# Low parts of four weight chunks, made by GpSimd in six pieces between expert tiles

## The chip, the cores and the metric

The kernel runs on one core of a Trainium2 chip. The metric is the device time of one execution in microseconds. The engines are TensorE (PE; PEld is its weight load), VectorE (DVE), ScalarE (ACT), GpSimd (POOL) and SyncE (SP), which issues most of the DMAs. Each engine runs its own instructions in program order, and they meet only at semaphores.

## The reference

Two transformer layers with cross attention act on x of shape (8, 256, 256), in float32:

```python
x = x + tanh(g_xattn[0]) * xattn0(layernorm(x), ctx)
x = x + tanh(g_ffn[0]) * (moe(layernorm(x)) + shared_expert(layernorm(x)))   # 8 experts, top 2
x = x + tanh(g_xattn[1]) * xattn1(layernorm(x), ctx, lens)
x = x + tanh(g_ffn[1]) * swiglu(layernorm(x))       # hidden size 1024
```

The change concerns the weights of the last line (gate, up and down, 256 by 1024 each) and the time at which they are prepared, which is during the mixture of experts of the second line.

## The kernel before, in words

**Split weights.** The shared expert and the last feed-forward stage multiply in three passes over values that are split in two: a high part, the value rounded to the type `F32R`, and a low part, the value less its high part. The weights of the last stage come in eight chunks (`NC1` is 8) of 128 partitions by `CHUNK` = 768 columns, 384 KB each. A chunk goes three steps. SyncE loads it to `stage[:, 0]`, one buffer for all chunks (`weights_in`, L361 to L366). ScalarE copies it, rounded, to `w_hi[c]` (`split1`, L1176 to L1178). GpSimd subtracts `w_hi[c]` from the stage and writes `w_lo[c]` (`split1`, L2008 to L2010). The semaphores are `w1_in`, `w1_hi` and `w1_lo`. The next chunk's load waits for `w1_lo`, as it overwrites the stage. Only the last stage, from some 394 us on, reads the parts.

**Expert tiles.** The tokens' rows are scattered by expert to a table in memory, `slots_x`, and this table is worked off in `FIT` = 39 tiles of 128 rows. SyncE loads the rows two tiles at a time to a ring of eight, `x_in` (`slots_in`, L351 to L359). Per tile `i` TensorE transposes the rows (`slot_turn`, L834), multiplies by the gate and up weights of the tile's expert (`expert_in`, four matmuls, L850), transposes the hidden rows (`unit_turn`, L863), and multiplies by the down weights (`expert_out`, L872 and L873). The tiles overlap. TensorE's order in step `i` is

```python
expert_in(i)
unit_turn(i - 1)      # waits for h_e of tile i - 1
slot_turn(i + 2)
expert_out(i - 2)
```

ScalarE's order in step `i` is `s_e` of tile `i` (silu, L1257), `xe` of tile `i + 2` (the transposed rows out of PSUM, L1251), in steps 2, 10, 18 and 26 `w_hi` of chunk 0, 1, 2 or 3 (L1178), and `y_e` of tile `i - 2` (the result times its routing weight, L1264). VectorE's order is `hx` of tile `i - 1` (L1780), `weight` and `target` of tile `i` (L1766, L1767; one column each), and `h_e` of tile `i` (L1774). GpSimd scatters the result of each tile to memory, by one indirect DMA (`rows_out`, L2061), and after the tiles 2, 10, 18 and 26 it subtracts a whole chunk:

```python
for i in range(FIT):
    rows_out(i)
    if i % 8 == 2 and i // 8 < NC1 // 2:
        split1(i // 8)
```

**SyncE's queue.** Chunk 0 is loaded ahead of the tiles. After the loads of the tile pairs 7, 11 and 15 (tiles 14 and 15, 22 and 23, 30 and 31) SyncE issues the chunks 1, 2 and 3, and after the last pair chunk 4. Chunks 4 to 7 are split in the attention stage that follows, by `step_c`, with one GpSimd operation each.

Of the kernel before, what the change touches and what calls it, by code (L numbers as in the profile page):

```python
# [27 lines left out]
F32 = mybir.dt.float32  # L28
# [3 lines left out]
ALU = mybir.AluOpType  # L32
# [25 lines left out]
NC1 = HID1 // P  # L58
# [3 lines left out]
RMS_SCALE = 1 / 16  # L62
CHUNK = 6 * P
EARLY = NT // 4
LASTC = (NCS - 1) * CHUNK
WSH = LASTC + 4 * P
C_ID, C_HM, C_VM, C_NH, C_W8, C_LE, C_RE, C_RQ, C_R0 = 0, 128, 136, 392, 396, 404, 408, 412, 416
# [3 lines left out]
def wait(eng, sem, n):  # L71

    if isinstance(n, int) and n <= 0:
        return
    eng.wait_ge(sem, n)


def build(nc, x, ctx_v, ctx_t, xw_kv, xw_qo, rw, moe_w, ffn_w, bias_kv, bias_qo, gx, gf, consts, sel, out):
    first = [-(-nc.sbuf_base // 32) * 32]

    def sb(name, shape, dt=F32, at=None):

        cur = first if at is None else at
        size = 4
        for s in shape[1:]:
            size *= s
        h = nc.alloc_sbuf_tensor_at(name, list(shape), dt, offset=cur[0])
        cur[0] += -(-size // 32) * 32
        assert cur[0] <= nc.sbuf_top, (name, cur)
        return h  # L90

    with ExitStack() as es:
# [7 lines left out]
        stage = sb("stage", [P, 2, CHUNK])  # L100
# [117 lines left out]
        w_hi = [sb(f"w_hi{c}", [P, CHUNK], F32R, rf if c < NC1 // 2 else rg) for c in range(NC1)]  # L218
        w_lo = [sb(f"w_lo{c}", [P, CHUNK], F32R, rf if c < NC1 // 2 else rg) for c in range(NC1)]
# [27 lines left out]
        def done(name):  # L247
            if name not in S:
                S[name] = es.enter_context(nc.semaphore(name))
            return S[name]  # L250
# [50 lines left out]
        def _(sp):  # L301
# [11 lines left out]
            for u in range(2):  # L313
                at = (FIRST + u) * CHUNK
# [9 lines left out]
            for n in range(2, NCS):  # L324
                u, at = n % 2, (FIRST + n) * CHUNK
# [35 lines left out]
            def weights_in(c):  # L361

                if c == 0:
                    sp.wait_ge(done("w0_lo0"), NCS // 2)
                wait(sp, done("w1_lo"), c)
                sp.dma_start(stage[:, 0], ffn_w[:, c * CHUNK:(c + 1) * CHUNK]).then_inc(done("w1_in"), 16)  # L366

            weights_in(0)
            for m in range(PAIRS):
                slots_in(m)  # L370
# [30 lines left out]
        def split_matmul(pe, dst, w_h, w_l, m_h, m_l, first, last):  # L401

            pe.matmul(dst, w_h, m_h, start=first, stop=False)  # L403
            pe.matmul(dst, w_h, m_l, start=False, stop=False)  # L404
            return pe.matmul(dst, w_l, m_h, start=False, stop=last)  # L405

        def back(c, ring, chunks):

            if c >= ring:
                return ring  # L410
            return c + chunks - max(k for k in range(chunks) if k % ring == c % ring)

        def weights(kind, kk):

            at = {"gate": 0, "up": 2 * P, "down": 4 * P}[kind] + kk * P
            return slice(at, at + P)

        def pe_front(pe, ph, g, bk):

            p = ph["name"]  # L420
            for f in range(2):
                wait(pe, done(p + "xn"), GT * (g + 1))
                if f == 0:
                    wait(pe, done(p + "x"), 2 * (g - 1))
                wait(pe, done(p + "xtl"), 2 * g + f)
                for t in range(GT):
                    mm = pe.transpose(bk[:, t * P:(t + 1) * P], f_xnb[:, t, f * P:(f + 1) * P], ident)
                mm.then_inc(done(p + "xt_ps"), 1)
                yield

        def pe_down(pe, ph, g, c, n):

            p = ph["name"]
            wait(pe, done(p + "hlo"), n + 1)
            for f in range(2):
                if c == 0:
                    wait(pe, done(p + "y"), 2 * g)
                w = weights("down", f)
                mm = split_matmul(pe, bank[5 + f][:, :], w_hi[c][:, w], w_lo[c][:, w], h_hi[:, c % 3, :], h_lo[:, c % 3, :],
                                  c == 0, c == ph["chunks"] - 1)  # L440
            mm.then_inc(done(p + "dn"), 1)

        def pe_tail(pe, ph, g, q, bk=bank[7]):

            p = ph["name"]
            wait(pe, done(p + "y"), 2 * (g + 1))
            if q == 1 and bk is bank[7]:
                wait(pe, done(p + "x"), 2 * g + 1)
            for t in range(2):
                for f in range(2):  # L450
                    mm = pe.transpose(bk[:, t * D + f * P:t * D + (f + 1) * P],
                                      y_t[:, f, (2 * q + t) * P:(2 * q + t + 1) * P], ident)
            mm.then_inc(done(p + "yt_ps"), 1)

        def pe_ffn(pe, ph, after):

            p, nch = ph["name"], ph["chunks"]

            def group(g, prev, nxt, split, after):
                front = pe_front(pe, ph, g + 1, bank[7]) if nxt else None  # L460
                for c in range(nch):
                    n = g * nch + c
                    if c == 0:
                        wait(pe, done(p + "xtl"), 2 * (g + 1))
                    if split:
                        wait(pe, done("w1_lo"), c + 1)
                    for kind, bk, freed in (("gate", bank[c % 2], "silu"), ("up", bank[2 + c % 2], "t")):
                        wait(pe, done(p + freed), n - back(c, 2, nch) + 1)
                        for kk in range(2):
                            w = weights(kind, kk)  # L470
                            mm = split_matmul(pe, bk[:, :], w_hi[c][:, w], w_lo[c][:, w],
                                              f_xt[:, g % 2, 0, kk, :], f_xt[:, g % 2, 1, kk, :], kk == 0, kk == 1)
                        mm.then_inc(done(p + kind + "_ps"), 1)
                    if c >= 2:
                        pe_down(pe, ph, g, c - 2, n - 2)
                    elif prev:
                        pe_down(pe, ph, g - 1, nch - 2 + c, n - 2)
                    if prev and c in ph["tail_at"]:
                        if c == ph["tail_at"][0]:

                            wait(pe, done(p + "xtl"), 2 * (g + 1))
                        pe_tail(pe, ph, g - 1, ph["tail_at"].index(c))
                    if nxt and c in ph["front_at"]:
                        next(front)
                    if c in after:
                        after[c]()

            group(0, False, True, True, after.get("first", {}))
            with pe.Fori(1, NG - 1) as g:
                group(g, True, True, False, {})  # L490
            group(NG - 1, True, False, False, after)
            for c in (nch - 2, nch - 1):
                pe_down(pe, ph, NG - 1, c, (NG - 1) * nch + c)


        def shared_weights(kind, kk, c):
# [3 lines left out]
            else:  # L500
                at = LASTC + {"both": 0, "down": 2 * P}[kind] + kk * P
            return slice(at, at + P)
# [491 lines left out]
        def act_split0(act, n):  # L994
# [4 lines left out]
            else:  # L999
                act.activation(both_units(ws_hi), both_raw(), ACT.Copy).then_inc(done("w0_hi"), 1)  # L1000
                act.activation(ws_hi[:, LASTC + 2 * P:], stage[:, 1, 4 * P:], ACT.Copy).then_inc(done("w0_hi"), 1)

# [39 lines left out]
        def both_units(t):  # L1042

            return t[:, LASTC:LASTC + 2 * P].rearrange("p (q k j) -> p q k j", q=2, k=2)

        def both_raw():

            return stage[:, 1, 0:4 * P].rearrange("p (k q j) -> p q k j", k=2, q=2)[:, :, :, 0:FS % P]
# [324 lines left out]
        def dve_split0(dve, n):  # L1373
# [5 lines left out]
            else:  # L1379
                at = slice(LASTC + 2 * P, WSH)  # L1380
                dve.wait_ge(done("w0_hi"), n + 2)
# [551 lines left out]
        def _(pool):  # L1933
# [71 lines left out]
                wait(pool, done("c_exp"), 2 * b)  # L2005
                power(pool, c_ss[:], c_ve[:], c_rq[:], rmsq_eps, b + 1, "c_rq")

            def split1(c):  # L2008
                pool.wait_ge(done("w1_hi"), c + 1)
                pool.tensor_tensor(w_lo[c][:], stage[:, 0], w_hi[c][:].bitcast(F32), ALU.subtract).then_inc(done("w1_lo"), 1)  # L2010

            def step_c(i, front=True, pre=True, out=True):
                if front:
# [43 lines left out]
            def rows_out(i):  # L2057

                pool.wait_ge(done("e_y"), i + 1)
                pool.wait_ge(done("e_to"), 2 * (i + 1))  # L2060
                pool.indirect_dma_start(out=rows_y, out_offset=bass.IndirectOffsetOnAxis(ap=target[:, i:i + 1], axis=0),  # L2061
                                        in_=y_e[:, i % 4, :], in_offset=None).then_inc(done(f"rows_y{i % 4}"), 16)
# [16 lines left out]

            for i in range(FIT):  # L2080
                rows_out(i)
                if i % 8 == 2 and i // 8 < NC1 // 2:
                    split1(i // 8)
            for r in range(4):
                pool.wait_ge(done(f"rows_y{r}"), 16 * ((FIT - r + 3) // 4))
            pool.wait_ge(done("b_x"), 8)
# [98 lines left out]
```

## Time and profile before

| what | us |
|---|---|
| median of 3 runs | 545.55 |
| lowest, highest run | 544.24, 548.22 |
| profiled execution | 545.21 |
| its span, first to last instruction | 543.5 |
| TensorE busy | 476.3 (88%) |
| VectorE busy | 295.9 (54%) |
| ScalarE busy | 235.6 (43%) |
| GpSimd busy | 180.6 (33%) |

Times in the trace are microseconds from the start of the span. The profiled execution's own time is 1.7 us longer than its span. A timeline's row gives the start, the duration, the engine, the line, the operation and what it writes and reads; brackets at its end hold the idle time of the engine ahead of it and what ended that. Matmuls are pipelined, so that the durations of neighbours overlap. PEclk is the granted clock of TensorE as a share of 2.4 GHz.

### The profile page before, as it was taken

Reading aid. Unit: us, or ns where it says so; the run is one execution under the profiler, and the core shown is the slowest. Engines: PE = TensorE matmul, PEld = TensorE weight load, DVE = VectorE, ACT = ScalarE, POOL = GpSimd, SP = SyncE. Lnnn points to the kernel's source line nnn. Section 1 sums busy time; section 2 is a strip of 40 time slices with the busy share of each in tenths; the row PEclk is TensorE's granted clock in tenths of the full one; section 3 lists DMA queues with packets and bytes.
Section 4 is the critical chain, followed back from the end, with each engine's and each line's share of the span. In section 5 each row is a group of like instructions: output and inputs, shape, how many; then the busy total and the mean of one; then the engine's idle time right before and its main releaser. Section 6 shows DMA issues by size and latency. Waiting matters only on the chain.

```text
span 543.5 us, 8316 instructions
## 1 busy us (share of the span) xinstructions
PE 476.3 (88%) x2688; PEld 372.5 (69%) x2688; DVE 295.9 (54%) x660; ACT 235.6 (43%) x473; POOL 180.6 (33%) x214
## 2 busy tenths in 40 slices
PE   0687789969996999999999869998799999999995
PEld 0454567757874677777778657777588878788784
DVE  2577978474333244344335589998853444544232
ACT  0254346323331444544432479988833233323322
POOL 1545304016663145345335566873200000000000
PEclk9988779998999899999999989999999999999998
DMA  7992035542223233433218702100000000010011
GB/s 277 348 300 60 1 81 131 127 90 89 91 93 119 60 120 107 144 120 109 88 59 149 145 18 59 30 2 2 1 1 0 1 12 29 0 39 1 0 40 39
DMA packets 35126, 43.18 MB, mean 79 GB/s; under 512 B 10800, under 2 KB 29104, under 8 KB 34960
## 3 DMA queue, kind: packets, MB, share of 16 engines
q1 hardware_dynamic: 30112, 27.30, 17.7%
q0 software_dynamic: 4272, 13.01, 8.7%
q10 hardware_dynamic: 704, 2.38, 1.2%
q8 instruction: 22, 0.36, 0.3%
q14 instruction: 16, 0.13, 0.1%
HBM read 26.05 MB, written 16.63 MB: 79 GB/s over the span
## 4 chain that ended last, share of the span: by engine, by line
PE 61%; DVE 13%; issue 9%; POOL 7%; ACT 6%; DMA 2%; SPq 0%; DVEq 0%; ACTq 0%; POOLq 0%
PE wide L850 8%; PE wide L403 7%; PE wide L405 7%; PE wide L404 7%; POOL slots_x L2054 6%; PE bank L660 4%; PE bank L403 3%; PE bank L405 3%; PE bank L404 3%; PE bank L872 3%; PE bank L873 3%; PE bank L682 2%; DMA x_sb<-in_x 1%; ACT c_e L1164 1%; PE wide L834 1%
## 5 line engine op out<-in xcount | busy, mean ns | idle before, releaser
L2061 POOL DMA_INDIRECT rows_y<-y_e,target x39 | 37.5, 962 | 67.8 <-ACT y_e L1264 66.9
L1415 DVE TENSOR_TENSOR h_sb<-s_sb,wide 128x512 f32<-128x512 f32 x32 | 22.0, 688 | 68.7 <-PE wide L405 53.8
L850 PE MATMUL wide<-wx,xe 128*128 x156 | 54.8, 475 | 1.1 <-ACT xe L1251 1.1
L1023 ACT ACTIVATE s_sb<-wide 128x512 f32<-128x512 f32 x32 | 19.1, 598 | 79.9 <-PE wide L405 79.9
L403 PE MATMUL wide<-f_xt,w_hi 128*128 128x512 f32 (+1 forms) x128 | 51.3, 401 | 0.5 <-DVE f_xt L1364 0.5
L405 PE MATMUL wide<-f_xt,w_lo 128*128 128x512 f32 (+1 forms) x128 | 50.0, 390 | 0.0
L404 PE MATMUL wide<-f_xt,w_hi 128*128 128x512 f32 (+1 forms) x128 | 49.8, 389 | 0.0
L2054 POOL DMA_INDIRECT slots_x<-xn,slot x32 | 31.8, 992 | 45.8 <-DVE slot L1752 27.8
L403 PE MATMUL wide<-xt,ws_hi 128*128 128x512 f32 x88 | 36.4, 413 | 2.9 <-DVE s_sb L1679 2.9
L850 PEld LDWEIGHTS wide<-wx,xe 128*128 128x128 f32 x156 | 30.0, 196 | 12.8 <-issue 3.3
L1226 ACT ACTIVATE s_sb<-wide 128x512 f32<-128x512 f32 x24 | 14.3, 597 | 49.4 <-PE wide L405 41.7
L404 PE MATMUL wide<-xt,ws_hi 128*128 128x512 f32 x88 | 35.3, 401 | 0.0
L405 PE MATMUL wide<-xt,ws_lo 128*128 128x512 f32 x88 | 35.2, 400 | 0.0
L1679 DVE TENSOR_TENSOR s_sb<-s_sb,wide 128x512 f32<-128x512 f32 x20 | 13.7, 684 | 33.7 <-PE wide L405 32.9
L403 PEld LDWEIGHTS wide<-f_xt,w_hi 128*128 128x128 f32 x128 | 24.0, 188 | 5.5 <-DVE f_xt L1364 0.9
L403 PE MATMUL bank<-h_hi,w_hi 128*128 128x512 f32 x64 | 25.3, 396 | 2.6 <-ACT y_t L1015 2.6
L405 PEld LDWEIGHTS wide<-f_xt,w_lo 128*128 128x128 f32 x128 | 24.0, 188 | 5.2
L404 PEld LDWEIGHTS wide<-f_xt,w_hi 128*128 128x128 f32 x128 | 24.1, 188 | 4.7
L1780 DVE COPY hx<-wide 128x256 f32<-128x256 f32 x20 | 8.5, 424 | 33.6 <-PE wide L863 33.6
L1264 ACT ACTIVATE y_e<-bank,weight 128x256 f32<-128x256 f32 x39 | 18.4, 473 | 18.8 <-PE bank L873 18.8
L1897 POOL TENSOR_TENSOR ve<-mv,cst 128x4 f32<-128x4 f32 x4 | 0.8, 200 | 75.3 <-DVE mv L1350 75.3
L1257 ACT ACTIVATE s_e<-wide 128x176 f32<-128x176 f32 x39 | 12.4, 317 | 29.9 <-PE wide L850 29.9
(238 smaller groups left out, 1206.4 us busy)
## 6 DMA issues: line engine op xcount, KB each, us to landing
slots_x<-fill SPq DMA_DIRECT2D x1, 5070.0 KB, 24.0
x_in<-slots_x SPq DMA_DIRECT2D x19, 260.0 KB, 2.8
stage<-in_ffn_w SPq DMA_DIRECT2D x8, 384.0 KB, 3.5
stage<-in_moe_w SPq DMA_DIRECT2D x6, 384.0 KB, 7.3
x_sb<-rows_y POOLq DMA_DIRECT2D x4, 512.0 KB, 9.5
x_sb<-rows_y POOLq DMA_DIRECT2D x2, 768.0 KB, 8.1
wx<-in_moe_w SPq DMA_DIRECT2D x10, 128.0 KB, 2.4
ctxv<-in_ctx_v ACTq DMA_DIRECT2D x1, 1024.0 KB, 8.1
```

Source lines behind the costliest of these rows:

```text
L403: pe.matmul(dst, w_h, m_h, start=first, stop=False)
L404: pe.matmul(dst, w_h, m_l, start=False, stop=False)
L405: return pe.matmul(dst, w_l, m_h, start=False, stop=last)
L660: mm = pe.matmul(bk[:, t * D:(t + 1) * D], src[:, kk, t * P:(t + 1) * P], xw[:, which, kk, :], start=kk == 0, stop=kk == 1)
L850: mm = pe.matmul(bank[i % 2][:, 0:GU], xe[:, i % 3, kk * P:(kk + 1) * P], wx[:, bass.ds(at_expert[i] + kk * GU, GU)], start=kk == 0, stop= ...
L872: pe.matmul(dst, hx[:, i % 2, 0:P], wx[:, bass.ds(at, D)], start=True, stop=False)
L873: pe.matmul(dst, hx[:, i % 2, P:D], wx[:, bass.ds(at + D, D)], start=False, stop=True)\
L1023: act.activation(s_sb[:, c % 2, :], bank[c % 2][:, :], ACT.Silu).then_inc(done(p + "silu"), 1)
L1264: act.activation(y_e[:, i % 4, :], out_banks[i % 2][:, 0:D], ACT.Copy, scale=weight[:, i:i + 1]).then_inc(done("e_y"), 1)
L1415: dve.tensor_tensor(h_sb[:, c % 2, :], s_sb[:, c % 2, :], bank[2 + c % 2][:, :], ALU.mult) .then_inc(done(p + "t"), 1)
L2054: pool.indirect_dma_start(out=slots_x, out_offset=bass.IndirectOffsetOnAxis(ap=slot[:, k, t:t + 1], axis=0), in_=xn[:, t, 2 * k:2 * k + 2 ...
L2061: pool.indirect_dma_start(out=rows_y, out_offset=bass.IndirectOffsetOnAxis(ap=target[:, i:i + 1], axis=0), in_=y_e[:, i % 4, :], in_offset ...
```

## The change

GpSimd's subtraction of a chunk takes a first and an end piece, of six (`PIECES`), and works on these columns alone. In the expert stage one piece of 128 columns stands after each of the tiles 2 to 7 of every eight, for the chunks 0 to 3. `w1_lo` counts six for a chunk, and the two waits for it (SyncE's before it refills the stage, TensorE's in the last stage) count in sixes. The calls in `step_c` keep the default, a whole chunk in one operation, which adds six.

```diff
+PIECES = 6
...
-                wait(sp, done("w1_lo"), c)
+                wait(sp, done("w1_lo"), PIECES * c)
                 sp.dma_start(stage[:, 0], ffn_w[:, c * CHUNK:(c + 1) * CHUNK]).then_inc(done("w1_in"), 16)
...
                     if split:
-                        wait(pe, done("w1_lo"), c + 1)
+                        wait(pe, done("w1_lo"), PIECES * (c + 1))
...
-            def split1(c):
+            def split1(c, first=0, end=PIECES):
                 pool.wait_ge(done("w1_hi"), c + 1)
-                pool.tensor_tensor(w_lo[c][:], stage[:, 0], w_hi[c][:].bitcast(F32), ALU.subtract).then_inc(done("w1_lo"), 1)
+                at = slice(first * CHUNK // PIECES, end * CHUNK // PIECES)
+                pool.tensor_tensor(w_lo[c][:, at], stage[:, 0, at], w_hi[c][:, at].bitcast(F32), ALU.subtract)\
+                    .then_inc(done("w1_lo"), end - first)
...
             for i in range(FIT):
                 rows_out(i)
-                if i % 8 == 2 and i // 8 < NC1 // 2:
-                    split1(i // 8)
+                if i % 8 >= 2 and i // 8 < NC1 // 2:
+                    split1(i // 8, i % 8 - 2, i % 8 - 1)
```

On GpSimd, from the scatter of tile 0 to the third chunk, before:

```order
L2061 DMA rows_y<-y_e_94,target_117 9088x256 [waits e_to,e_y] x3
L2010 TENSOR_TENSOR w_lo0_148<-stage_55,w_hi0_140 128x768 [waits w1_hi]
L2061 DMA rows_y<-y_e_94,target_117 9088x256 [waits e_to,e_y] x8
L2010 TENSOR_TENSOR w_lo1_149<-stage_55,w_hi1_141 128x768 [waits w1_hi]
L2061 DMA rows_y<-y_e_94,target_117 9088x256 [waits e_to,e_y] x8
L2010 TENSOR_TENSOR w_lo2_150<-stage_55,w_hi2_142 128x768 [waits w1_hi]
```

On GpSimd in the changed kernel, from the scatter of tile 6 to the first piece of chunk 1 (lines are three further on there for the scatter, two for the subtraction):

```order
L2064 DMA rows_y<-y_e_94,target_117 9088x256 [waits e_to,e_y]
L2012 TENSOR_TENSOR w_lo0_148<-stage_55,w_hi0_140 128x128 [waits w1_hi]
L2064 DMA rows_y<-y_e_94,target_117 9088x256 [waits e_to,e_y]
L2012 TENSOR_TENSOR w_lo0_148<-stage_55,w_hi0_140 128x128 [waits w1_hi]
L2064 DMA rows_y<-y_e_94,target_117 9088x256 [waits e_to,e_y] x3
L2012 TENSOR_TENSOR w_lo1_149<-stage_55,w_hi1_141 128x128 [waits w1_hi]
```

The end of chunk 0 has moved from behind the scatter of tile 2 to behind that of tile 7, and the first piece of chunk 1 stands where the whole chunk stood, behind that of tile 10.

On SyncE in the changed kernel, from the load of tile pair 4 to that of pair 15 (the same rows as before, with lines one lower there; what has changed is the count for which `w1_lo` is waited):

```order
L360 DMA x_in_116<-slots_x 128x2x260 [waits e_to,e_xt_ps] x4
L367 DMA stage_55<-in_ffn_w 128x768 [waits w1_lo]
L360 DMA x_in_116<-slots_x 128x2x260 [waits e_to,e_xt_ps] x4
L367 DMA stage_55<-in_ffn_w 128x768 [waits w1_lo]
L360 DMA x_in_116<-slots_x 128x2x260 [waits e_to,e_xt_ps] x4
```

Nothing moves in this queue, but each stage load, and the row loads behind it, now wait for a later place in GpSimd's.

## Rows read from the trace of the kernel before

**Rows 1.** The page: the chain that ended last, by engine.
```profile
PE 61%; DVE 13%; issue 9%; POOL 7%; ACT 6%; DMA 2%; SPq 0%; DVEq 0%; ACTq 0%; POOLq 0%
```

**Rows 2.** The chain in order of time, 180 to 290 us: start, length, what.
```profile
212.09 0.77 DVE weight L1766
...
214.06 0.26 DVE h_e L1774
```

**Rows 3.** Timeline of TensorE, 200 to 222 us.
```profile
207.66 1.35 PE L850 MATMUL wide<-wx,xe 128*128 x4
208.84 0.38 PE L863 MATMUL bank<-cst,h_e 128*128 128x128 f32 x2
...
212.63 1.35 PE L850 MATMUL wide<-wx,xe 128*128 x4
214.36 0.44 PE L863 MATMUL bank<-cst,h_e 128*128 128x128 f32 x2 [0.38 <-DVE h_e L1774]
214.64 0.38 PE L834 MATMUL wide<-cst,x_in 128*128 128x128 f32 x2
...
215.72 1.41 PE L850 MATMUL wide<-wx,xe 128*128 x4
...
218.27 1.35 PE L850 MATMUL wide<-wx,xe 128*128 x4
```

**Rows 4.** Timeline of VectorE, 200 to 222 us.
```profile
207.12 0.15 DVE L1766 TENSOR_TENSOR weight<-x_in 128x1 f32<-128x1 f32 x1
...
207.31 0.33 DVE L1774 TENSOR_TENSOR h_e<-s_e,wide 128x176 f32<-128x176 f32 x1
...
212.09 1.84 DVE L1766 TENSOR_TENSOR weight<-x_in 128x1 f32<-128x1 f32 x1
...
213.98 0.32 DVE L1774 TENSOR_TENSOR h_e<-s_e,wide 128x176 f32<-128x176 f32 x1
```

**Rows 5.** Timeline of GpSimd, 150 to 350 us.
```profile
203.92 0.96 POOL L2061 DMA_INDIRECT rows_y<-y_e,target  x1 [1.81 <-ACT y_e L1264]
...
211.09 0.97 POOL L2061 DMA_INDIRECT rows_y<-y_e,target  x1 [1.53 <-ACT y_e L1264]
212.09 1.81 POOL L2010 TENSOR_TENSOR w_lo<-stage,w_hi 128x768 fp32r<-128x768 f32 x1
...
305.00 0.19 POOL L1901 TENSOR_TENSOR ve<-mv,cst 128x2 f32<-128x2 f32 x1 [4.91 <-DVE mv L1590]
```

**Rows 6.** Timeline of ScalarE, 200 to 222 us.
```profile
204.79 0.83 ACT L1178 ACTIVATE w_hi<-stage 128x768 fp32r<-128x768 f32 x1
205.52 0.47 ACT L1264 ACTIVATE y_e<-bank,weight 128x256 f32<-128x256 f32 x1
206.56 0.32 ACT L1257 ACTIVATE s_e<-wide 128x176 f32<-128x176 f32 x1 [0.57 <-PE wide L850]
```

**Rows 7.** SyncE's timeline at chunk 1; landing times of chunks 1 to 4.
```profile
197.94 0.46 SPq L366 DMA_DIRECT2D stage<-in_ffn_w  x1
...
DMA to landing us min/median/max: 3.3/3.5/3.7
```

**Rows 8.** TensorE's rows behind three gaps; windows behind them (PEclk third from the end).
```profile
54.74 1.98 PE L521 MATMUL bank<-kv_raw,ctxt 128*128 128x256 f32 x4 [1.86 <-DVE a_out L1568]
65.05 0.67 PE L539 MATMUL bank<-cst,kn_sb 128*128 128x128 f32 x2 [1.63 <-DVE kn_sb L1545]
308.28 0.66 PE L648 MATMUL bank<-cst,c_xnb 128*128 128x128 f32 x4 [1.50 <-POOL c_xnb L1987]
...
55.00:58.00 3.00, 3.00 (x9) 2.34 (x9) 2.93 (x6) 0.00 (x0) 2.62 (x2) 0.50 0.00 0
58.00:60.00 2.00, 2.00 (x13) 1.84 (x13) 1.93 (x8) 1.54 (x5) 1.17 (x2) 0.93 0.01 4
65.00:68.00 3.00, 2.29 (x10) 1.89 (x11) 2.32 (x5) 0.70 (x3) 0.00 (x0) 0.52 0.00 0
309.00:313.00 4.00, 3.38 (x20) 2.79 (x20) 3.97 (x10) 1.83 (x2) 3.76 (x7) 1.00 0.69 103
```

## The prediction, made blind

> **What bounds the kernel now.** I read the chain that ended last first, by engine: TensorE holds 61% of it, GpSimd 7% [rows 1]. So a change on GpSimd counts only where GpSimd makes TensorE wait. The same chain in order of time shows such a place. In the expert stage it runs from matmul to matmul, but after tiles 2, 10, 18 and 26 it leaves TensorE for VectorE's `weight` and then `h_e` [rows 2] (the second of four alike). The reader is to see that `weight`, an addition of one column, is what TensorE waited for.
>
> Next the timeline of each engine there. TensorE starts the four L850 matmuls of a tile at 207.66, 212.63, 215.72 and 218.27 [rows 3]. The first two starts are two tiles apart, 4.97 us, so an undisturbed tile takes 2.485 us. TensorE has no gap in it and is the bound. The tile from 212.63 takes 3.09 us and the next 2.55 us: 0.605 + 0.065 = 0.67 us lost. VectorE's timeline gives the reason: `weight` takes 0.15 us at 207.12 and 1.84 us at 212.09 [rows 4], and in that stretch GpSimd runs its 1.82 us subtraction of the whole chunk, from 212.09 too [rows 5]. VectorE is held until GpSimd ends. `h_e` then starts at 213.98 and TensorE's L863 0.38 us later, at 214.36 [rows 3, 4].
>
> **What the change takes away.** Four whole subtractions go, at tiles 2, 10, 18 and 26, and each cost 0.67 us: 4 x 0.67 = 2.68 us won, if the pieces cost nothing. A piece has a sixth of the columns. No row of before has its shape. The smallest GpSimd addition takes 0.19 us for 2 columns and the whole subtraction 1.82 us for 768 [rows 5]; I take 0.19 + (1.82 - 0.19) / 6 = 0.46 us, with 0.30 (a plain sixth) and 0.65 (0.19 more) as ends. Each of the 24 pieces can hold VectorE for that long. The cover is VectorE's lead: the `h_e` of 207.31 would release TensorE at 207.31 + 0.38 = 207.69, and the L863 that uses it starts at 208.84 [rows 3, 4], so VectorE is 1.15 us ahead. A hold of 0.46, even of 0.65, stays inside. Should the cover be gone, a piece costs up to its own length. GpSimd itself has room: 0.96 us of row scatter [rows 5] and 0.46 us of a piece in a tile of 2.485 us.
>
> The Trainium skill (SBUF — State Buffer, section "SBUF: two separate sides") says that VectorE and GpSimd share a port pair as an exclusive lock, held for a whole instruction, with the loser blocked. The 1.84 us `weight` agrees. Taken alone the rule speaks against the change, since it makes 24 locks of 4; by it and without the lead above the pieces would cost up to 24 x 0.46 = 11 us, and with the lead nothing.
>
> **What the change moves.** This decides. SyncE refills the single staging buffer only when the chunk in it is split, and now that is at six counts a chunk, not one. The last piece of chunk 0 stands behind the scatter of tile 7, not of tile 2. In before, chunk 1's load went out at 197.94 [rows 7] and ScalarE used it at 204.79 [rows 6], so a load that lands in 3.3 to 3.7 us (median 3.5) [rows 7] had 6.85 us. Now, in the clock of before: the scatter of tile 7 starts at 203.92 and takes 0.96 [rows 5], to 204.88; the piece 0.46; the landing 3.5; and for each of four hand-overs (scatter to piece, piece to SyncE, landing to ScalarE, ScalarE to VectorE) 0.04 us, as GpSimd takes from the end of a scatter (211.09 + 0.96) to 212.09 [rows 5]. SyncE issues the load at 204.88 + 0.46 + 2 x 0.04 = 205.42, and ScalarE has the chunk at 205.42 + 3.5 + 0.04 = 208.96. ScalarE comes to its copy `w_hi` at 204.79 and so waits 4.17 us.
>
> Queued behind that copy on ScalarE are `y_e` of tile 8 and `s_e` of tile 11. In before they start 0.73 us apart, copy to `y_e`, and `s_e` at 206.56 [rows 6]. Now `y_e` is at 209.69. `s_e` follows it 0.37 later (0.47 less 0.10, the overlap seen between the copy's 0.83 and the 0.73), at 210.06; it takes 0.32 [rows 6], then 0.04 and 0.38 to L863: 210.80, against 208.84 in before [rows 3]. TensorE loses 1.96 us, and 0.12 for a slow restart (the 0.67 less the 0.55 by which L863 itself came late at 214.36, since it was due 1.18 us after 212.63): 2.08 us per chunk. Nothing earlier on TensorE needs the late work: tile 12's rows were copied ahead of `w_hi`, and `h_e` of tile 10 was already done. Afterwards TensorE is again the bound and can't catch up.
>
> This happens for chunks 1, 2 and 3. Chunk 0 is loaded long before, and chunk 4 is loaded when the tiles are nearly over and used in the later attention stage, so its delay costs nothing. 3 x 2.08 = 6.24 us lost, 2.68 won: 3.56 us slower. Behind the waiting SyncE stands also the load of tiles 16 and 17. SyncE is free of the chunk's load at 205.42 + 0.46, the length of that issue [rows 7], which is 205.88; if the rows land as slowly as a weight chunk (3.7), they are there at 209.6, ahead of the transposes of tile 16 at 214.64 [rows 3]: nothing, with 5 us of cover.
>
> **TensorE's clock.** Each wait leaves TensorE idle from 207.66 + 1.35 = 209.01 to 210.80, 1.79 us. After idle times of 1.86 and 1.63 us the granted clock fell: it is 0.50, which is 1.2 GHz, in 55 to 58 us and 0.93 in the two us behind, and 0.52 in 65 to 68; after 1.50 us it stayed at 1.00, which is 2.4 GHz [rows 8]. So I am at the edge. A fall costs 3 x 0.50 + 2 x 0.07 = 1.64 us of full-speed work. The expert stage has no second gap near the wait, as those earlier places had, so I count a fall after one wait of three: 1.64 us.
>
> The Trainium skill (TensorE: Matmul & The Clock Gate, section "Why this matters for your kernels") asks only for gaps longer than 1.79 us to be avoided; by it there would be no fall, and 548.8 us. The falls after 1.63 and 1.86 us differ from it, and the measurement decides, so I leave "no fall" as a rival.
>
> **The sum.** The profiled execution took 545.2 us (its span 543.5 and 1.7 around it), 0.3 below the median 545.55. 545.2 - 2.68 + 6.24 + 1.64 = 550.4 us, 0.9% above the median.
>
> **Rivals.**
> 1. No fall of the clock: 545.2 + 3.56 = 548.8. For it: 1.50 us without a fall, and a landing at 3.3 with a piece of 0.30 shortens the gap to 1.43. Against it: 1.63 us with one.
> 2. On the other side, clearly slower: the clock falls after two or all three waits. Place: the L863 behind ScalarE's late `s_e` in tiles 11, 19 and 27. Price 1.64 each: 552.0 and 553.7. [...] Against it: those earlier gaps had others close by.
> 3. The wait does not come, because the load lands in time or ScalarE's lateness is absorbed: 545.2 - 2.68 = 542.5. For it only that TensorE has tile 12 prepared; against it, the load moves by 7.5 us (197.94 to 205.42) and had 6.85 - 3.5 = 3.35 us to spare.
> 4. The pieces hold VectorE past its lead, at 0.1 to 0.3 us in each of 24 tiles: 2 to 7 us on top, some 555. Against it: 1.15 us of lead.
>
> **How the numbers follow.** Forecast (waits, one fall) 0.40, rival 1 0.23, rival 2 0.25, rival 3 0.08, rival 4 0.04. The forecast's own range is 549.3 to 551.6 (three times what a landing of 3.3 to 3.7 or a piece of 0.30 to 0.65 changes). The range 546.5 to 554 leaves out rival 3 below, and rival 4 and part of 553.7 above. A measurement of this kernel can tell about 1%, 540.1 and 551.0. Faster by over 1%: 0.02, as even 542.5 is inside. Slower by over 1%: all of rivals 2 and 4, and a sixth of the forecast: 0.36. Within 1%: 0.62.
>
> **What would show it.** Right: `weight` never over some 0.6 us; 24 GpSimd subtractions of about 0.46; ScalarE idle some 4 us ahead of `w_hi` in tiles 10, 18 and 26, put down to the DMA of the stage; TensorE idle 1.8 us ahead of L863 three times; the stage loads issued right behind a piece, some 7.5 us later. Wrong: no wait on the stage in ScalarE, or a stretch of eight tiles that lasts 20 us or less. A clock of 0.5 after these waits tells forecast, rival 1 and rival 2 apart.

## The result and the profile after

| | before | changed |
|---|---|---|
| median, 16 runs each | 544.71 us | 548.6 us |
| lowest, highest | 542.61, 548.22 | 546.67, 550.07 |
| ratio, 95% interval | | 1.0069 (1.0049 to 1.009) |
| profiled execution (span) | 545.21 (543.5) | 549.5 (547.8) |

The change makes the kernel 0.7% slower: less than 1%, and clear of its interval. The median is 1.8 us below the forecast of 550.4 and beside rival 1 (548.8), the case without a fall of TensorE's clock. As a difference, 5.2 us were forecast with a fall and 3.56 without one; the medians lie 3.9 us apart.

Lines in the changed kernel are one to three higher. First GpSimd's timeline, against [rows 5]: the scatter of tile 7, the last piece of chunk 0, and the scatter of the next tile.

```profile
201.28 0.98 POOL L2064 DMA_INDIRECT rows_y<-y_e,target  x1 [1.29 <-ACT y_e L1265]
202.30 0.46 POOL L2012 TENSOR_TENSOR w_lo<-stage,w_hi 128x128 fp32r<-128x128 f32 x1
207.73 0.98 POOL L2064 DMA_INDIRECT rows_y<-y_e,target  x1 [4.97 <-ACT y_e L1265]
```

SyncE's timeline, against [rows 7], and the landing times of the stage loads in the expert stage:

```profile
202.78 0.35 SPq L367 DMA_DIRECT2D stage<-in_ffn_w  x1
...
DMA to landing us min/median/max: 3.2/3.5/3.6
```

The load goes out 0.02 us behind the piece. In before it had long gone by then. ScalarE's timeline, against [rows 6]:

```profile
206.25 0.84 ACT L1179 ACTIVATE w_hi<-stage 128x768 fp32r<-128x768 f32 x1 [3.99 <-DMA stage<-in_ffn_w]
206.99 0.46 ACT L1265 ACTIVATE y_e<-bank,weight 128x256 f32<-128x256 f32 x1
207.35 0.31 ACT L1258 ACTIVATE s_e<-wide 128x176 f32<-128x176 f32 x1
...
228.21 0.84 ACT L1179 ACTIVATE w_hi<-stage 128x768 fp32r<-128x768 f32 x1 [4.06 <-DMA stage<-in_ffn_w]
250.31 0.84 ACT L1179 ACTIVATE w_hi<-stage 128x768 fp32r<-128x768 f32 x1 [4.20 <-DMA stage<-in_ffn_w]
```

The bracket says what is new: idle for 4 us, ended by the stage's DMA. In before these three copies had no bracket. TensorE's timeline, against [rows 3]:

```profile
205.02 1.35 PE L851 MATMUL wide<-wx,xe 128*128 x4
208.08 0.44 PE L864 MATMUL bank<-cst,h_e 128*128 128x128 f32 x2 [1.72 <-DVE h_e L1775]
...
230.05 0.44 PE L864 MATMUL bank<-cst,h_e 128*128 128x128 f32 x2 [1.79 <-DVE h_e L1775]
...
252.15 0.44 PE L864 MATMUL bank<-cst,h_e 128*128 128x128 f32 x2 [1.92 <-DVE h_e L1775]
```

These are TensorE's only gaps in the stage once the tiles run. The four gaps of 0.38 us of before are gone. The bracket names VectorE, the last hand, though VectorE had itself waited 2.94 us for ScalarE ahead of the first of them. VectorE's rows for `weight`, and for `target` behind it, show that no piece holds it for long, where [rows 4] had 1.84 us (minimum, median, maximum in ns). More of the pieces hold `target` (0.45 us in place of 0.21) than `weight`.

```profile
L1767 DVE TENSOR_TENSOR weight<-x_in x39: 148/150/415, 173.1 to 277.8; 128x1 f32<-128x1 f32 x39
L1768 DVE SCALAR_TENSOR_TENSOR target<-x_in,unused x39: 205/214/451, 173.2 to 277.9; 128x1 uint32<-128x1 f32 x39
```

Last, the granted clock in windows behind the three gaps, against [rows 8] (PEclk third from the end): it stayed at 1.00, the level of 2.4 GHz.

```profile
208.00:211.00 3.00, 2.92 (x15) 2.19 (x16) 0.92 (x5) 1.46 (x5) 2.28 (x3) 1.00 0.24 87
230.00:233.00 3.00, 2.95 (x16) 2.23 (x17) 0.89 (x4) 1.46 (x5) 2.29 (x3) 1.00 0.24 87
252.00:255.00 3.00, 2.85 (x13) 1.99 (x14) 1.01 (x5) 1.43 (x5) 2.29 (x3) 1.00 0.27 89
```

**Where the time went.** The time from the start of the scatter of tile 0 to that of tile 38 measures the expert stage alone. The two rows of before:

```profile
185.71 0.96 POOL L2061 DMA_INDIRECT rows_y<-y_e,target  x1 [15.51 <-ACT y_e L1264]
...
282.00 0.95 POOL L2061 DMA_INDIRECT rows_y<-y_e,target  x1 [2.49 <-ACT y_e L1264]
```

That is 96.29 us. After the change it is 100.07 us, 3.78 us more, by the rows below. The spans differ by 4.3 us. What is left, 0.5 us, is of both signs: the stage began 1.98 us earlier, and what follows it took 2.5 us longer (264.0 against 261.5; the end of the experiments tells why).

```profile
183.73 0.96 POOL L2064 DMA_INDIRECT rows_y<-y_e,target  x1 [15.11 <-ACT y_e L1265]
...
283.80 0.96 POOL L2064 DMA_INDIRECT rows_y<-y_e,target  x1 [2.49 <-ACT y_e L1265]
```

### The profile page after: what moved, and what is told of

Read it like the earlier page. It is cut to its first block, busy times and chain, and to the rows that moved or that the text cites. A ratio compares the mean times of both kernels' runs of the same rounds, so it can differ in the third digit from the quotient of the medians.

```text
span 547.8 us, 8340 instructions
## 1 busy us (share of the span) xinstructions
PE 473.0 (86%) x2688; PEld 370.9 (68%) x2688; DVE 294.4 (54%) x660; ACT 234.5 (43%) x473; POOL 185.4 (34%) x234
## 4 chain that ended last, share of the span: by engine, by line
PE 47%; issue 15%; POOL 13%; DVE 13%; ACT 6%; DMA 3%; SPq 0%; DVEq 0%; POOLq 0%; ACTq 0%
PE wide L404 7%; PE wide L406 7%; PE wide L405 6%; POOL slots_x L2057 6%; PE bank L661 5%; POOL rows_y L2064 4%; PE bank L404 3%; PE bank L406 3%; PE bank L405 3%; PE wide L851 2%; PE bank L683 2%; POOL w_lo L2012 2%; ACT c_e L1165 1%; DMA x_sb<-in_x 1%; DVE a_xnb L1467 1%
## 5 line engine op out<-in xcount | busy, mean ns | idle before, releaser
L851 PE MATMUL wide<-wx,xe 128*128 x156 | 54.4, 472 | 1.1 <-ACT xe L1252 1.1
L851 PEld LDWEIGHTS wide<-wx,xe 128*128 128x128 f32 x156 | 30.0, 196 | 12.6 <-issue 3.0
L406 PE MATMUL bank<-h_hi,w_lo 128*128 128x512 f32 x64 | 25.0, 390 | 0.0
```

The costliest lines, as they stand in the source:

```text
L851: mm = pe.matmul(bank[i % 2][:, 0:GU], xe[:, i % 3, kk * P:(kk + 1) * P], wx[:, bass.ds(at_expert[i] + kk * GU, GU)], start=kk == 0, stop= ...
```

## The experiments

Theory A is that of the prediction: the whole subtractions cost 0.67 us each and the pieces nothing, but the last piece comes so late that the refill of the single stage makes ScalarE, and then TensorE, wait. Theory B is that the pieces cost by themselves.

| kernel | stage us | total against before, 95% interval |
|---|---|---|
| before | 96.29 | |
| changed, three profiles | 100.07, 99.77, 99.34 | 1.0069 (1.0049 to 1.009) |
| six pieces, two buffers | 93.64 | 0.9969 (0.9942 to 0.9995) |
| three pieces, one buffer | 93.64 | 0.9964 (0.9941 to 0.9986) |
| five pieces, last behind tile 6 | 93.64 | 0.9988 (0.9963 to 1.0012) |
| two pieces | 94.46 | 1.0018 (0.9996 to 1.004) |
| whole behind tile 7 | 108.22 | 1.0244 (1.0218 to 1.027) |
| whole behind tile 7, two buffers | 97.48 | one run, 547.79 us |
| four sixths behind tile 7 | 104.18 | one run, 553.34 us |

**Two buffers.** The second half of the stage is free during the tiles; chunks 1 and 3 go there, on all three engines. The wait of a load is then for the chunk before the last.

```diff
-                wait(sp, done("w1_lo"), PIECES * c)
-                sp.dma_start(stage[:, 0], ffn_w[...])
+                if c == 1:
+                    sp.wait_ge(done("w0_lo1"), NCS // 2 + 1)
+                wait(sp, done("w1_lo"), PIECES * (c - 1 if c <= NC1 // 2 else c))
+                sp.dma_start(stage[:, c % 2 if c < NC1 // 2 else 0], ffn_w[...])
```

> The 24 pieces stay, but chunks 1 and 3 are loaded to the second half of the stage, which is free during the tiles, so that no load waits for a split that has just ended. Theory A (the refill of the one buffer comes late): no wait of ScalarE on the stage, no gap on TensorE ahead of L863, and only the gain is left: 544.7 - 2.7 = 542.0 us. Theory B (the pieces themselves cost, by holding VectorE or the scatters): as with the change, about 548.6 us.

Measured: 542.25 us beside 543.54 of before. ScalarE's copies have no wait, and TensorE has no gap once the tiles run. Its four copies stand 19.89 us apart, eight tiles of 2.485 us. The two ends of the stage on GpSimd's timeline:

```profile
182.69 0.96 POOL L2066 DMA_INDIRECT rows_y<-y_e,target  x1 [15.41 <-ACT y_e L1267]
...
276.33 0.96 POOL L2066 DMA_INDIRECT rows_y<-y_e,target  x1 [2.50 <-ACT y_e L1267]
```

That is 93.64 us with all 24 pieces in it: the pieces cost nothing, the refill costs 100.07 - 93.64 = 6.43 us, and the gain against before is 2.65 us. Theory B falls.

**Three pieces, one buffer.**

```diff
-                if i % 8 >= 2 and i // 8 < NC1 // 2:
-                    split1(i // 8, i % 8 - 2, i % 8 - 1)
+                if i % 8 in (2, 3, 4) and i // 8 < NC1 // 2:
+                    split1(i // 8, 2 * (i % 8 - 2), 2 * (i % 8 - 1))
```

> One buffer, three pieces of 256 columns behind tiles 2, 3 and 4 of every eight. A piece takes 0.19 + 1.63 / 3 = 0.73 us, inside VectorE's lead of 1.15. The refill goes out behind the scatter of tile 4, three tiles (7.5 us) earlier than with the change, so the 4 us of ScalarE's wait go. Theory A: 542.0 us, no gap on TensorE. Theory B: half as many holds, about half of the loss left, 546 to 547 us.

Measured: 541.52 us, 93.64 us in the stage, no gap. It gains what two buffers gain, without the second buffer. Its interval lies wholly below before, and so does that of two buffers: both beat both kernels.

**Five pieces, the last two in one behind tile 6.**

```diff
+                if 2 <= i % 8 <= 6 and i // 8 < NC1 // 2:
+                    split1(i // 8, i % 8 - 2, PIECES if i % 8 == 6 else i % 8 - 1)
```

> Five pieces: four of 128 columns behind tiles 2 to 5 and one of 256 behind tile 6. In the clock of before the refill goes out at 201.15 + 0.96 + 0.73 + 0.08 = 202.9 and lands at 206.5, so ScalarE waits 1.7 us for the stage in three tiles. Theory A, with ScalarE 4.17 - 1.96 = 2.2 us ahead of TensorE's need: the wait is there and costs nothing, 542.0 us. If ScalarE has no such lead, 3 x 1.7 = 5.1 us on top, 547 us. Theory B: 547 to 548 us.

Measured: the wait is there on ScalarE's timeline, and the stage is again 93.64 us without a gap.

```profile
202.96 0.84 ACT L1179 ACTIVATE w_hi<-stage 128x768 fp32r<-128x768 f32 x1 [1.42 <-DMA stage<-in_ffn_w]
222.80 0.84 ACT L1179 ACTIVATE w_hi<-stage 128x768 fp32r<-128x768 f32 x1 [1.38 <-DMA stage<-in_ffn_w]
242.94 0.84 ACT L1179 ACTIVATE w_hi<-stage 128x768 fp32r<-128x768 f32 x1 [1.63 <-DMA stage<-in_ffn_w]
```

So ScalarE has a lead of over 1.6 us: waits of 1.4 to 1.6 us cost TensorE nothing, waits of 4 us cost it 2. That fits a lead of some 2.2 us, as expected. The total of 543.69 us can't be told from before, though; more on that below.

**Whole subtraction behind tile 7.**

```diff
+                if i % 8 == 7 and i // 8 < NC1 // 2:
+                    split1(i // 8)
```

> No pieces: one subtraction of 768 columns as in the kernel before, but behind tile 7 of every eight. The refill goes out 1.82 - 0.46 = 1.36 us later than with the change. Theory A: ScalarE waits some 5.5 us three times, TensorE's gap is about 3.1 us, 3 x 3.44 = 10.3 us lost and 0.7 for the hold behind chunk 3: 542.0 + 11.0 = 553 us, and up to 558 us if the clock falls after each gap. Theory B: without pieces the time is that of before, 544.7 us.

Measured: 557.67 us, at the upper end. ScalarE waits 5.26, 5.45 and 5.66 us. On TensorE's timeline each chunk has the gap of the hold and then the gap of the refill (the middle hold, 0.66 too, is left out):

```profile
205.59 0.44 PE L864 MATMUL wide<-cst,h_e 128*128 128x128 f32 x2 [0.66 <-DVE h_e L1775]
210.40 0.44 PE L864 MATMUL bank<-cst,h_e 128*128 128x128 f32 x2 [2.03 <-DVE h_e L1775]
...
235.36 0.69 PE L864 MATMUL bank<-cst,h_e 128*128 128x128 f32 x2 [2.23 <-DVE h_e L1775]
...
255.31 0.44 PE L864 MATMUL wide<-cst,h_e 128*128 128x128 f32 x2 [0.66 <-DVE h_e L1775]
260.52 0.44 PE L864 MATMUL bank<-cst,h_e 128*128 128x128 f32 x2 [2.43 <-DVE h_e L1775]
```

The windows behind the three refill gaps tell of the clock: it fell behind the first and the second, and not behind the third.

```profile
212.00:214.00 2.00, 2.00 (x5) 1.22 (x4) 0.00 (x0) 0.48 (x1) 1.25 (x2) 0.50 0.18 66
...
235.36:237.00 1.64, 1.64 (x6) 1.55 (x7) 0.87 (x4) 0.81 (x3) 1.33 (x2) 0.50 0.22 80
...
260.50:263.00 2.50, 2.48 (x12) 1.89 (x13) 0.91 (x4) 1.30 (x4) 1.80 (x3) 1.00 0.18 59
```

The sum by theory A is 93.64 + 11.0 + 2 x 1.64 = 107.9 us for the stage; measured 108.22. The gaps are shorter than the 3.1 us expected, as TensorE had already lost time to the hold just ahead. The price of a fall can be read without the expectation, from the starts of L851 at 2.485 us a tile: the third chunk, with no fall, lost 3.67 us over three tiles; the first two lost 4.90 and 5.06 us though their gaps were 0.40 and 0.20 us shorter. That is 1.63 and 1.59 us a fall.

**The same with two buffers.** The edit is that of the two runs together.

> The whole subtraction behind tile 7, as in the run that took 557.7 us, but with chunks 1 and 3 in the second buffer. Theory A (in that run the late refill cost, the place of the subtraction did not): 96.3 us from the scatter of tile 0 to that of tile 38, four gaps of about 0.7 us, no wait of ScalarE on the stage, 543.5 us in all. Rival (a subtraction behind tile 7 costs by its place): 100 us or more.

Measured: 97.48 us, four gaps of 0.66 to 0.67, no wait on the stage. The late refill, with the two falls of the clock behind its gaps, thus made the 10.7 us between 97.48 and 108.22. The place costs something too, 97.48 against 96.29, so the expectation of 96.3 was 1.2 us low, and the single run of 547.79 us lies above the 543.5 expected. Rows of VectorE and then of GpSimd show why the place costs:

```profile
202.56 2.12 DVE L1769 TENSOR_TENSOR weight<-x_in 128x1 f32<-128x1 f32 x1
...
201.85 0.96 POOL L2066 DMA_INDIRECT rows_y<-y_e,target  x1 [1.81 <-ACT y_e L1267]
202.84 1.82 POOL L2014 TENSOR_TENSOR w_lo<-stage,w_hi 128x768 fp32r<-128x768 f32 x1
```

GpSimd's subtraction starts only at 202.84, and lasts 1.82 us. `weight` is held from its own start, 0.28 us earlier, while GpSimd is still in the scatter. In all four places it takes 2.12 to 2.13 us.

**Two pieces.**

```diff
+                if i % 8 in (2, 3) and i // 8 < NC1 // 2:
+                    split1(i // 8, 3 * (i % 8 - 2), 3 * (i % 8 - 1))
```

> One buffer, two pieces of 384 columns behind tiles 2 and 3 of every eight, so the refill is early. A piece takes 0.19 + 1.63 / 2 = 1.0 us. Theory A, with VectorE 1.15 us ahead: held for 1.0 us it is still in time, no gap on TensorE ahead of L863, 93.6 us from the scatter of tile 0 to that of tile 38, as with three pieces. If the lead is smaller than 1.0 us, eight gaps, up to 8 x 0.3 us. Theory B (the price goes with the columns held, not with the longest hold): 96.3 us as before.

Measured: a miss, by a little. The pieces take 1.00 us as expected and TensorE shows no gap, but the stage takes 94.46 us, 0.82 more than with three pieces. Behind tile 3 `weight` takes 1.34 us: it started ahead of the piece again, by 0.31 us (the rows below, of VectorE and then of GpSimd), and was held for longer than the piece lasts, past the lead of 1.15 us. L864 then starts 0.05 us late, and with the slow restart 0.2 us per chunk is lost. The total, 544.69 us, is no gain at all.

```profile
193.85 1.34 DVE L1767 TENSOR_TENSOR weight<-x_in 128x1 f32<-128x1 f32 x1
...
194.16 1.00 POOL L2012 TENSOR_TENSOR w_lo<-stage,w_hi 128x384 fp32r<-128x384 f32 x1
```

**Four sixths behind tile 7.**

```diff
+                if i % 8 in (2, 3, 7) and i // 8 < NC1 // 2:
+                    split1(i // 8, min(i % 8 - 2, 2), PIECES if i % 8 == 7 else i % 8 - 1)
```

> One buffer; pieces of 128 columns behind tiles 2 and 3 and one of 512 behind tile 7, 0.19 + 1.63 x 4 / 6 = 1.28 us, so that the refill goes out 0.82 us later than with the change. Theory A: TensorE's gaps become 2.5 to 2.7 us, and from the scatter of tile 0 to that of tile 38 it takes 100.1 + 3 x 0.82 = 102.5 us and 0.1 to 0.5 for the holds, if the clock stays up. If gaps longer than the change's 1.7 to 1.9 us bring the clock down, the granted clock is 0.5 behind some of them, 1.6 us each: up to 107.5 us.

Measured: gaps of 2.02, 2.01 and 2.40 us, shorter than expected, and 104.18 us. The clock fell once, behind the gap of 2.40 us, that ends at 253.54 (the three gaps, then the windows behind them):

```profile
207.98 0.44 PE L864 MATMUL bank<-cst,h_e 128*128 128x128 f32 x2 [2.02 <-DVE h_e L1775]
...
230.57 0.44 PE L864 MATMUL bank<-cst,h_e 128*128 128x128 f32 x2 [2.01 <-DVE h_e L1775]
...
253.54 0.44 PE L864 MATMUL bank<-cst,h_e 128*128 128x128 f32 x2 [2.40 <-DVE h_e L1775]
...
208.00:211.00 3.00, 3.00 (x16) 2.28 (x17) 0.90 (x4) 1.47 (x5) 2.28 (x3) 1.00 0.24 87
231.00:234.00 3.00, 3.00 (x17) 2.25 (x15) 1.31 (x6) 1.37 (x4) 2.26 (x4) 1.00 0.24 87
253.50:256.00 2.50, 2.46 (x9) 2.09 (x10) 0.91 (x4) 0.84 (x3) 1.65 (x2) 0.59 0.18 59
```

102.5 + 1.64 = 104.1 us; measured 104.18. The gaps are shorter because the long piece holds VectorE past its lead one tile earlier: that tile takes 2.82 us in place of 2.485, without a gap in the rows. By the starts of L851 the first two chunks lost 2.71 us each and the third, with a gap 0.39 us longer, 4.72: 1.62 us for its fall.

**The changed kernel twice more, for the clock.** No edit, but for a comment in the second.

> The changed kernel once more, for TensorE's clock behind its three gaps of 1.7 to 1.9 us, of which none lowered it in the first profile. As forecast (one fall in three gaps): about one fall in this run, 1.6 us in the tile stage, 101.7 us from the scatter of tile 0 to that of tile 38. Rival (gaps of this length do not lower it here): none, 100.1 us.

> The changed kernel a third time, for the same question: as forecast 101.7 us from the scatter of tile 0 to that of tile 38 and one fall of the clock; rival 100.1 us and none.

Measured: stages of 99.77 and 99.34 us, gaps of 1.54, 1.64, 1.94 and of 1.56, 1.53, 1.75 us, and a clock of 1.00 behind each. With the first profile that is no fall in nine gaps. The forecast's fall isn't there. The totals of these two runs are 547.39 and 545.20 us, beside a single run of before of 542.91.

**What the totals add.** The stage's gain of 2.65 us comes out in the totals as 1.7, 2.0 and 0.7 us (543.5 times one less the ratio), and with two pieces 1.83 becomes a loss of 1.0. The mean granted clock of the runs differs: 0.9715 in 29 runs of before, 0.9684 with two buffers, 0.9701 with three pieces, 0.9674 with five; for two pieces 0.9668 against 0.9705. Taking the difference of clock times 541 us as time lost to it gives 1.7, 0.8, 2.2 and 2.0 us, so totals of -1.0, -1.9, -0.4 and +0.2 us, each inside its interval. That price is at the high end: among the 29 runs of before themselves, a clock lower by 0.01 goes with 2.5 us more (a straight line through them, give or take 0.4), not 5.4. At that price 0.8, 0.4, 1.0 and 0.9 us are lost, and the totals would be -1.9, -2.3, -1.6 and -0.9 us, the last outside its interval of -0.2 to +2.2. The runs with two pieces also take 2.2 us outside their span, where those of before take 1.7. That is 0.4 us of the difference, and its cause is not known.

The profiles show a place. Behind the expert stage, from 300 to 325 us, where the next attention begins and TensorE has gaps of 1.5, 0.7 and 3.2 to 3.5 us, the mean clock is 0.80 with five pieces and 0.93 with three:

```profile
300.00:325.00 25.00, 18.40 (x173) 14.91 (x172) 18.16 (x36) 14.64 (x28) 15.59 (x19) 0.80 0.21 35
```

```profile
300.00:325.00 25.00, 18.13 (x189) 14.60 (x190) 20.12 (x42) 15.49 (x29) 16.27 (x22) 0.93 0.30 59
```

The changed kernel itself shows both, 0.81 in its first profile and 0.93 in the next:

```profile
300.00:325.00 25.00, 19.27 (x137) 15.69 (x136) 16.52 (x35) 10.60 (x21) 14.19 (x20) 0.81 0.49 91
```

```profile
300.00:325.00 25.00, 19.30 (x150) 15.86 (x149) 17.41 (x36) 12.84 (x25) 15.67 (x21) 0.93 0.49 92
```

What matters is the gap of 1.5 us ahead of the transposes of `c_xnb` (L648 in before, [rows 8]). In seven of the eleven profiles the clock fell to 0.5 within 3 us behind it, and from the last scatter to the end of the span took 262.9 to 264.0 us. In the other four (before, three pieces, and the changed kernel's second and third) it stayed at 1.00 there, and the rest took 261.3 to 261.5 us. So this fall goes with some 1.4 to 2.7 us of a total, and it comes and goes in one and the same kernel. That the clock is the whole of what separates stages from totals is argued, not shown; one profile of a kernel can't tell how often its clock falls there, and why it does stays open.

## Why the prediction was right, and where it was off

- **The whole subtractions cost 0.67 us each.** Right: 2.68 us forecast, 96.29 - 93.64 = 2.65 us measured.
- **A piece takes 0.46 us and VectorE's lead hides it.** Right: 0.46 us (holds of up to 0.45 in the changed kernel), and the run with two buffers has all 24 pieces and no gap. The cover is narrower than the forecast had it for long pieces, as a hold can be 0.3 us longer than the piece.
- **SyncE's refill is released behind tile 7.** Right: 0.46 for the piece, 0.02 to 0.04 for a hand-over, 3.5 for the landing, as summed.
- **ScalarE waits 4.17 us, TensorE loses 2.08 us, three times.** Right: 3.99, 4.06 and 4.20 us, and 6.43 / 3 = 2.14 us (2.04 and 1.90 in the two later profiles, from 99.77 and 99.34). Two buffers, and an earlier last piece, each took the loss away.
- **Chunk 4 and the loads of rows cost nothing.** Right as far as the rows show: in the changed kernel no engine waits for a row load once the tiles run, and its second and third profiles take 261.3 and 261.5 us behind the stage, as before does.
- **The clock falls after one of three waits, 1.64 us.** This step failed. I counted one fall because gaps of 1.63 and 1.86 us had lowered the clock in the first attention stage, and I named their close neighbours as the difference without giving it enough weight. Nine gaps of 1.53 to 1.94 us in the tile stage, with dense work on both sides, lowered nothing. The price of a fall was right: 1.64 us forecast, 1.63, 1.59 and 1.62 us measured in the experiments. The Trainium skill's advice on gaps (TensorE: Matmul & The Clock Gate, section "Why this matters for your kernels") agreed for the change's own gaps, but gaps of 2.03, 2.23 and 2.40 us in the experiments, shorter than the ones it warns of, did bring the clock down.

The trace of before held a warning that the prediction did not use. A gap of 2.72 us ahead of L822, between dense matmuls, left the clock at 1.00, though gaps of 1.63 and 1.86 us had lowered it. In the changed kernel's first profile that same gap lowered it. Before, then changed:

```profile
110.93 0.46 PE L822 MATMUL bank<-r_mask,before 128*128 128x128 f32 x2 [2.72 <-issue]
...
111.00:114.00 3.00, 2.77 (x14) 2.25 (x15) 1.29 (x2) 1.61 (x2) 0.00 (x0) 1.00 1.12 206
```

```profile
109.68 0.46 PE L823 MATMUL bank<-r_mask,before 128*128 128x128 f32 x2 [2.72 <-issue]
...
110.00:113.00 3.00, 2.77 (x10) 2.13 (x9) 1.05 (x2) 1.86 (x3) 0.00 (x0) 0.58 1.10 220
```

Of the eleven profiles, seven have a fall behind this gap and four have none. So the length of a gap, from which the prediction argued in its clock term and its first rival, does not settle by itself whether the clock falls; what does stays open.

The number needs a caution. Without the clock term the forecast would have been 548.8 us, and 548.6 was measured, but so close a match is partly luck. The forecast's starting point of 545.2 us was one execution, 0.5 us above the median of before (544.71); as differences, 3.56 us were forecast, 3.78 measured in the first profile's stage and 3.9 between the medians. The stage itself came out at 3.05 to 3.78 us more in the three profiles.

## What to carry to other kernels

A piece of work that is spread out in order to fit gaps also ends later, and everything that is released by its end moves with it; look first for a single buffer whose refill waits for the last piece. Place the last piece as early as the holds allow (three pieces behind tiles 2 to 4 here) or give the refill a second buffer, and the same split gains 0.3 to 0.4% where it cost 0.7%. Read the lead of each engine on the path (1.15 us for VectorE and some 2.2 us for ScalarE here) out of the timeline: a wait costs little more than what exceeds it.

## What the runs showed of the hardware that was not expected

VectorE's two-operand instruction can be held before GpSimd's subtraction begins: 2.12 us beside a subtraction of 1.82 us that starts 0.28 us later, and 1.34 us beside one of 1.00 us that starts 0.31 us later. Both times GpSimd was then in the scatter ahead of the subtraction. A scatter by itself does not hold it: in before a `weight` takes 0.15 us inside the scatter of 203.92.

```profile
204.63 0.15 DVE L1766 TENSOR_TENSOR weight<-x_in 128x1 f32<-128x1 f32 x1
```

The same length of gap does not always decide over TensorE's clock: gaps of 2.03 and 2.23 us lowered it and one of 2.43 us did not, in one execution, and one gap of 2.72 us lowered it in seven executions of eleven.
